# Splitting layer 2's last unit, carrying it into the next turn, and loading the top weights late

### Which function is being tuned?

```python
e = stack([tbl_f[ids[:, f]] for f in range(39)], axis=1)        # (1024, 39, 16)
x0, xk, direct = e, e, []
for idx, (W, b) in enumerate([(w0, b0), (w1, b1), (w2, b2)]):   # W: (39, fk, 128)
    z = relu(einsum('bhd,bkd,hks->bsd', x0, xk, W) + b[None, :, None])
    if idx != 2:
        xk = z[:, :64, :]; direct.append(z[:, 64:, :])
    else:
        direct.append(z)
z = concatenate(direct, axis=1).sum(-1)                          # (1024, 256)
h = concatenate([z, dense_ctx], axis=1)
h = maximum(h @ W_top1 + b_top1, 0); h = maximum(h @ W_top2 + b_top2, 0)
y = h @ W_top3
```

### Which lines change?

- Layer 2's unit 2e (three chunks) changes its kind from native to LATE: ScalarE makes its high parts, GpSimd its low parts, behind those of layer 1's unit 1d. It has its own tiles late_hi and late_lo.
- It is formed behind 1d instead of behind 1b, and its contraction, called 2g, moves into the next turn, behind 0b. The outputs and the sum of layer 2 follow one turn later. The first turn is taken out of the loops.
- The chunks of layer 2 are numbered anew: native 2c and 2a take chunks 11 to 18, and w2 has 11 split chunks instead of 8.
- For room in SBUF, w0 is staged in the products' ring, and the weights wt1 and wt2 of the top layers share the places of h1 and of the context; they are loaded near the end instead of at the start.

```diff
 UNITS = {
...
-    "2a": (NATIVE, 12, 16), "2b": (POOL, 0, 4), "2c": (NATIVE, 8, 12), "2d": (POOL, 4, 8),
-    "2e": (NATIVE, 16, C1 - 1), "2s": (STACKED, C1 - 1, C1),
+    "2a": (NATIVE, 15, C1 - 1), "2b": (POOL, 0, 4), "2c": (NATIVE, 11, 15), "2d": (POOL, 4, 8),
+    "2e": (LATE, 8, 11), "2s": (STACKED, C1 - 1, C1),
 }
-SPLIT = [3, 12, 8]
+
+UNITS["2g"] = UNITS["2e"]
+SPLIT = [3, 12, 11]
...
-          ["0a", "0b", "2b", "2a", "2c", "2d", "1a", "1b", "2e", "1c", "1d", "1e"],
+          ["0a", "0b", "2b", "2a", "2c", "2d", "1a", "1b", "1c", "1d", "2e", "1e"],
...
-         ["0b", "0a", "2a", "2c", "2b", "1a", "2d", "2e", "2s", "1b", "1c", "1e", "1d", "1s"],
-         ["2a", "2c", "2b", "2d", "2e", "2s"])
+         ["0b", "2g", "0a", "2a", "2c", "2b", "1a", "2d", "1b", "1c", "2s", "1e", "1d", "1s"],
+         ["2g", "2a", "2c", "2b", "2d", "2s", "2e"])
...
+            def late_low_parts(t):
+                pool.wait_ge(hi_ready, count(HIGHS, t, "2e", SPLIT_KINDS))
+                place = slot(t if t is END else 0, "2e")
+                nc.gpsimd.tensor_tensor(late_lo[:, :, :], prod[:, place, 0:UNIT - 1, :], late_hi[:, :, :].bitcast(F32), ALU.subtract
+                                        ).then_inc(late_lo_ready, 1)
...
                 low_parts(t, "1d")
+                late_low_parts(t)
                 gather(t + 4, half, 0, EARLY)
...
-            for i in range(3):
-                sp.dma_start(wt1c_sb[CTX * i:CTX * (i + 1)], wt1[2 * P:, :]).then_inc(top_loaded, 16)
-            for dst, src in ((wt1_sb[:], wt1[0:2 * P, :].rearrange("(c p) n -> p c n", p=P)),
-                             (wt2_sb[:], wt2.rearrange("(c p) n -> p c n", p=P)),
-                             (wt3_sb[:], wt3), (bt1_sb[:], bt1), (bt2_sb[:], bt2)):
+            for dst, src in ((wt3_sb[:], wt3), (bt1_sb[:], bt1), (bt2_sb[:], bt2)):
...
             sp.wait_ge(prod_ready, count(FORMED, TILES - 2, "2e"))
             for i in range(3):
-                sp.dma_start(ctx_sb[CTX * i:CTX * (i + 1)], ctx_t).then_inc(top_loaded, 16)
+                rows = slice(CTX * i, CTX * (i + 1))
+                sp.dma_start(ctx_sb[rows, :], ctx_t).then_inc(top_loaded, 16)
+                sp.dma_start(wt1c_sb[rows, :], wt1[2 * P:, :]).then_inc(top_loaded, 16)
+            sp.dma_start(wt1_sb, wt1[0:2 * P, :].rearrange("(c p) n -> p c n", p=P)).then_inc(top_loaded, 16)
+
+            sp.wait_ge(top_hi_ready, 2)
+            sp.wait_ge(top_lo_ready, 2)
+            sp.dma_start(wt2_sb, wt2.rearrange("(c p) n -> p c n", p=P)).then_inc(wt2_loaded, 16)
...
                 form(t, t + 1, 1 - half, "1a", x1)
                 form(t, t + 1, 1 - half, "1b", x1)
-                form(t, t, half, "2e", x2)
                 dve.wait_ge(x1_swapped, 4 * (t + 2))
                 form(t, t + 1, 1 - half, "1c", x1)
-                stacked_low_parts(t, "2s")
                 form(t, t + 1, 1 - half, "1d", x1)
                 low_parts(t, "1c")
+                form(t, t, half, "2e", x2)
                 form(t, t + 1, 1 - half, "1e", x1)
-                sum2(t)
...
+                stacked_low_parts(t, "2s")
+                if not first:
+                    sum2(t - 1)
...
-            def turn(t, last=False):
+            def turn(t, first=False, last=False):
                 high_parts(t, "0a")
                 outputs1(t, t)
                 high_parts(t, "2b")
+                if not first:
+                    outputs2(t, "2g", t - 1)
                 direct1(t)
                 factor1(t)
                 high_parts(t, "2d")
                 factor1_swapped()
                 direct0(t + 1)
                 high_parts(t, "1b")
-                high_parts(t, "2s")
                 high_parts(t, "1c")
                 high_parts(t, "1d")
-                outputs2(t, t)
+                high_parts(t, "2s")
+                late_high_parts(t)
                 if not last:
                     copy_rep(t + 2)
                 high_parts(t, "1s")
```

More of the change, by code:

```diff
@@ L42 @@
 UNIT = 4
-NATIVE, OWN, POOL, STACKED = range(4)
+NATIVE, OWN, POOL, STACKED, LATE = range(5)
+SPLIT_KINDS = (OWN, POOL, LATE)
 UNITS = {
@@ L77 @@
 FORMED = (["0a", "0b", "1a", "1b", "1c", "1d", "1e"],
-          ["0a", "0b", "2b", "2a", "2c", "2d", "1a", "1b", "2e", "1c", "1d", "1e"],
+          ["0a", "0b", "2b", "2a", "2c", "2d", "1a", "1b", "1c", "1d", "2e", "1e"],
           ["2b", "2a", "2d", "2c", "2e"])
 HIGHS = (["0a", "1b", "1c", "1d", "1s"],
-         ["0a", "2b", "2d", "1b", "2s", "1c", "1d", "1s"],
-         ["2b", "2d", "2s"])
+         ["0a", "2b", "2d", "1b", "1c", "1d", "2s", "2e", "1s"],
+         ["2b", "2d", "2s", "2e"])
 OWN_LOWS = (["0a", "1c", "1s"],
-            ["0a", "2s", "1c", "1s"],
+            ["0a", "1c", "2s", "1s"],
             ["2s"])
@@ L89, with count @@
 TAKEN = (["0a", "0b", "1a", "1b", "1c", "1e", "1d", "1s"],
-         ["0b", "0a", "2a", "2c", "2b", "1a", "2d", "2e", "2s", "1b", "1c", "1e", "1d", "1s"],
-         ["2a", "2c", "2b", "2d", "2e", "2s"])
+         ["0b", "2g", "0a", "2a", "2c", "2b", "1a", "2d", "1b", "1c", "2s", "1e", "1d", "1s"],
+         ["2g", "2a", "2c", "2b", "2d", "2s", "2e"])
 RING = 4
 POOL_RING = 2
-def count(steps, t, unit=None, kinds=range(4), ago=0):
+def count(steps, t, unit=None, kinds=range(5), ago=0):
     start, turn, end = steps
@@ L119 @@
 assert len(FORMED[1]) % RING == 0
-assert [UNITS[u][0] for u in FORMED[0][1 - RING:]] == [UNITS[u][0] for u in FORMED[1][1 - RING:]]
+assert slot(START, "1e") == slot(0, "1e")
 H1 = 512
@@ L125 @@
 CTX = 16
-TOP_LOADS = 11
+TOP_LOADS = 10
 WRITES = 3
@@ L156, in tower @@
         pool_hi = sb("pool_hi", [P, POOL_RING, UNIT, TILE], F32R)
+        late_hi = sb("late_hi", [P, UNIT - 1, TILE], F32R)
+        late_lo = sb("late_lo", [P, UNIT - 1, TILE], F32R)
         pool_lo = sb("pool_lo", [P, POOL_RING, UNIT, TILE], F32R)
@@ L160, in tower @@
         direct2 = sb("direct2", [P, TILE])
-        w0_sb = sb("w0_sb", [P, C0, SIZE])
+        w0_sb = sb("w0_sb", [P, C0 - SPLIT[0], SIZE])
         w1_sb = sb("w1_sb", [P, C1 - 1 - SPLIT[1], SIZE])
@@ L176, in tower @@
         z = sb("z", [P, 2, BATCH])
-        wt1_sb = sb("wt1_sb", [P, 2, H1])
-        wt1c_sb = sb("wt1c_sb", [3 * CTX, H1])
-        wt2_sb = sb("wt2_sb", [P, M1, H2])
         wt3_sb = sb("wt3_sb", [P, M2])
@@ L189, in tower @@
         w1_staged, w2_staged, w0b_staged = staged(0, P, SPLIT[1]), staged(1, P, SPLIT[2]), staged(2, P, C0)
-        ws_staged = staged(3, P, 2)
+        ws_staged = staged(3, P, 2 + C0)
+        w0a_staged = ws_staged[:, 2:, :]
+        ws_staged = ws_staged[:, 0:2, :]
         with ExitStack() as passing:
@@ L206, in tower @@
         h1 = sb("h1", [P, M1, BANK])
-        ctx_sb = sb("ctx_sb", [3 * CTX, BATCH])
+        ctx_or_wt2 = sb("ctx_or_wt2", [P, BATCH])
+        wt1_sb = h1[:, 0:2, :]
+        wt1c_sb = h1[0:3 * CTX, 2, :]
+        ctx_sb = ctx_or_wt2[0:3 * CTX, :]
+        wt2_sb = ctx_or_wt2[:, :].rearrange("p (c n) -> p c n", c=M1)
         h1_lo0 = sb("h1_lo0", [P, M1, BANK], F32R)
@@ L258, in tower @@
         top_loaded = sem("top_loaded")
+        wt2_loaded = sem("wt2_loaded")
         prod_ready = sem("prod_ready")
@@ L266, in tower @@
         used = {NATIVE: sem("native_used"), OWN: sem("own_used"), POOL: sem("pool_used"),
-                STACKED: sem("stacked_used")}
+                STACKED: sem("stacked_used"), LATE: sem("late_used")}
+        late_lo_ready = sem("late_lo_ready")
         x1_ready = sem("x1_ready")
@@ L301, in low_parts @@
                 i = POOL_LOWS[0 if t is START else 1].index(unit) % POOL_RING
-                pool.wait_ge(hi_ready, count(HIGHS, t, unit, (OWN, POOL)))
+                pool.wait_ge(hi_ready, count(HIGHS, t, unit, SPLIT_KINDS))
                 nc.gpsimd.tensor_tensor(pool_lo[:, i, 0:end - first, :], prod[:, slot(t, unit), 0:end - first, :],
@@ L372, in _ @@
                 low_parts(TILES - 2, unit)
+            late_low_parts(TILES - 2)
             for unit in POOL_LOWS[2]:
                 low_parts(END, unit)
+            late_low_parts(END)
         @block.sync
@@ L379, in _ @@
             sp.dma_start(offsets_sb[:], offsets).then_inc(ids_loaded, 16)
-            sp.dma_start(w0_sb[:], w0a).then_inc(w0_loaded, 16)
+            sp.dma_start(w0a_staged, w0a).then_inc(w0_loaded, 16)
             sp.dma_start(w0b_staged, w0b).then_inc(w0b_loaded, 16)
@@ L495, in _ @@
             dve.wait_ge(w0b_loaded, 16)
-            nc.vector.tensor_tensor(w0_sb[:], w0_sb[:], w0b_staged, ALU.add).then_inc(w0_ready, 1)
-            for i, (w, w_hi, w_lo) in enumerate(((w0_sb[:, 0:SPLIT[0], :], w0_hi[:], w0_lo[:]),
+            w0_staged = w0b_staged[:, 0:SPLIT[0], :]
+            nc.vector.tensor_tensor(w0_staged, w0a_staged[:, 0:SPLIT[0], :], w0_staged, ALU.add).then_inc(w0_ready, 1)
+            nc.vector.tensor_tensor(w0_sb[:], w0a_staged[:, SPLIT[0]:, :], w0b_staged[:, SPLIT[0]:, :], ALU.add
+                                    ).then_inc(w0_ready, 1)
```

(83 more changed lines are left out.)

### Where does the old version spend its time?

One profiled execution on the slowest core, in us unless ns is written; L12 is line 12 of the kernel. 1 busy time (PEld: TensorE's weight loads), 2 busy tenths in 40 slices (PEclk: granted clock), 3 DMA queues, 4 the chain that ended last, 5 costly groups with the idle time before them and its releaser, 6 DMA issues.

```text
span 1228.0 us, 14017 instructions
## 1 busy us (share of the span) xinstructions
PE 1195.4 (97%) x3894; PEld 731.6 (60%) x3894; DVE 1074.1 (87%) x695; ACT 781.4 (64%) x866; POOL 916.1 (75%) x457
## 2 busy tenths in 40 slices
PE   2899999999999999999999999999999999999999
PEld 1456666665666666566665666666556666665666
DVE  1789999999989999999999999999999999999973
ACT  1466666666666666666667666666766666676673
POOL 6687778778777877877787787778778778874540
PEclk9999999999999999999999999999999999999999
DMA  7997555566655456655556765555666555566000
GB/s 177 238 210 164 129 125 122 130 160 156 143 123 130 117 135 160 157 138 123 127 118 142 157 160 128 127 127 115 150 156 155 131 124 120 125 152 154 6 0 1
DMA packets 65547, 163.19 MB, mean 133 GB/s; under 512 B 20865, under 2 KB 38305, under 8 KB 53250
## 3 DMA queue, kind: packets, MB, share of 16 engines
q1 hardware_dynamic: 55298, 160.45, 54.9%
q0 software_dynamic: 10240, 2.64, 2.2%
HBM read 158.67 MB, written 4.20 MB: 133 GB/s over the span
## 4 chain that ended last, share of the span: by engine, by line
POOL 59%; issue 25%; PE 12%; DVE 1%; DMA 1%; ACT 1%; POOLq 0%; SPq 0%; DVEq 0%; ACTq 0%
POOL pool_lo L304 35%; POOL gathered L314 24%; PE ps L723 5%; PE ps L728 2%; PE ps L730 2%; PE ps L729 2%; DVE prod L537 1%; DMA x_rot<-x_rows 1%; PE ps L786 0%; ACT ps L821 0%; ACT pool_hi L824 0%; PE ps L788 0%; PE ps L787 0%; PE ps L796 0%; DMA gathered<-table,rows_sb 0%
## 5 line engine op out<-in xcount | busy, mean ns | idle before, releaser
L537 DVE TENSOR_TENSOR prod<-x_spread,ps 128x2048 f32<-128x2048 f32 (+1 forms) x416 | 723.3, 1790 | 101.0 <-ACT ps L821 72.5
L304 POOL TENSOR_TENSOR pool_lo<-prod,pool_hi 128x2048 fp32r<-128x2048 f32 x128 | 588.3, 4610 | 191.1 <-ACT pool_hi L824 190.7
L723 PE MATMUL ps<-prod,w_sb 128*128 128x512 f32 x1408 | 631.1, 593 | 0.5 <-DVE prod L537 0.5
L723 PEld LDWEIGHTS ps<-prod,w_sb 128*128 128x128 f32 x1408 | 266.5, 189 | 275.4 <-issue 252.0
L314 POOL DMA_INDIRECT gathered<-table,rows_sb x320 | 324.7, 1015 | 84.5 <-issue 79.0
L821 ACT ACTIVATE ps<-ps,b_sb 32x512 f32<-32x512 f32 (+1 forms) x384 | 248.1, 646 | 133.0 <-PE ps L713 114.8
L824 ACT ACTIVATE pool_hi<-prod 128x2048 fp32r<-128x2048 f32 x128 | 245.0, 1914 | 132.6 <-DVE prod L537 132.6
L728 PE MATMUL ps<-pool_lo,w_hi 128*128 128x512 f32 x512 | 230.3, 450 | 4.6 <-POOL pool_lo L304 0.8
L729 PE MATMUL ps<-pool_hi,w_lo 128*128 128x512 f32 x512 | 200.1, 391 | 0.0
L730 PE MATMUL ps<-pool_hi,w_hi 128*128 128x512 f32 x512 | 200.0, 391 | 0.0
L824 ACT ACTIVATE own_hi<-prod 128x1536 fp32r<-128x1536 f32 x64 | 108.7, 1698 | 83.7 <-DVE prod L537 83.7
(11 more groups left out here) (61 smaller groups left out, 457.8 us busy)
## 6 DMA issues: line engine op xcount, KB each, us to landing
x_spread<-x_rows SPq DMA_DIRECT2D x256, 256.0 KB, 5.8
x_rot<-x_rows SPq DMA_DIRECT2D x32, 768.0 KB, 8.0
x_rot<-x_rows SPq DMA_DIRECT2D x32, 576.0 KB, 5.2
x_spread<-x_rows SPq DMA_DIRECT2D x128, 128.0 KB, 2.8
x_rot<-x_rows SPq DMA_DIRECT2D x32, 256.0 KB, 8.4
x_rep<-x_rows SPq DMA_DIRECT2D x32, 192.0 KB, 2.9
x_rot<-x_rows SPq DMA_DIRECT2D x32, 192.0 KB, 5.3
gathered<-table,rows_sb POOLq DMA_INDIRECT x320
```

The source lines that it names most:

```text
L304: nc.gpsimd.tensor_tensor(pool_lo[:, i, 0:end - first, :], prod[:, slot(t, unit), 0:end - first, :], pool_hi[:, i, 0:end - first, :].bitca ...
L537: last = nc.vector.tensor_tensor(prod[0:rows, slot(t, unit), c - first:c - first + m, :], left(rows, c, m), right(rows, c, m), ALU.mult)
L723: mm = nc.tensor.matmul(out_ps, w_native[rows, c - native_first, :], prod[rows, slot(t, unit), c - first, :], start=begin, stop=finish)
```

### How long did it take before?

| what | value |
|---|---|
| median of 3 runs | 1229.17 us (1227.15 to 1231.46) |
| the profiled execution's own time | 1229.84 us |
| span of the profiled execution | 1228.0 us |
| PE (TensorE matmul) busy | 1195.4 us, 97% |
| DVE (VectorE) busy | 1074.1 us, 87% |
| POOL (GpSimd) busy | 916.1 us, 75% |
| ACT (ScalarE) busy | 781.4 us, 64% |
| DMA | 133 GB/s over the span |
| chain that ended last | POOL 59%, issue 25%, PE 12% |

### What happened to the run time?

Change in run time: +5.8%.

The changed kernel takes 1300.63 us (median of 4 runs, 1298.97 to 1301.37) against 1229.29 us before: 1.0578 of the time, 95% interval 1.0557 to 1.0600. It is 71 us slower, and lies far outside the predicted range.

A forecast was written before the change was run, and what follows sets the result against it. The prediction took TensorE to bound the kernel in steady state, busy 97% of the span. Its terms summed as 1229 - 16 - 6 + 3 = 1210 us, range 1202 to 1222 us.

The forecast's parts named there:

- VectorE's work is unchanged: VectorE over a turn: the prediction claimed its work stays as before and gave it no term in the sum.
- the saving on TensorE: TensorE per turn: three native chunks become split, 3 x (0.86 - 0.69), about 0.5 us; 16 us over 32 tiles.
- TensorE's waits would shrink: TensorE before two layer 2 units: of some 0.4 us of waits per turn, half won, 6 us over 31 turns.
- The counter-case: GpSimd overruns the turn, waits for ScalarE's high parts staying at 2 us: turn 36.5 us, kernel 1246 us; slower 0.06.
- GpSimd's sum: GpSimd per turn: 31.1 us plus 3.4 us for the late low part, 34.5 us; claimed to fit about 35.1 us.
- The end: Kernel's end: first top layer's weights come behind the late unit, so ScalarE's copies start some 3 us later; costs 3 us.

### Why was the prediction wrong?

The forecast was 1210 us, 19 us faster than before; measured were 1300.6 us, 71 us slower.

**The main cause: an instruction of VectorE that reads two operands from SBUF stands still while GpSimd subtracts.** In the changed kernel VectorE's low part of unit 1c, which reads both its operands from SBUF, is issued while GpSimd makes the low part of 1b. It takes 4.98 us instead of 2.28 us, ending 2.14 us after GpSimd's does, and the turn takes 38.12 us instead of 35.95 us. With nothing changed but that instruction's second operand, read from PSUM instead of SBUF (its values are then wrong, its size and waits the same), it took 2.29 us in the midst of GpSimd's work, the turn 36.19 us and the kernel 1239.8 us instead of 1300.6 us. So 61 of the 71 us lost come back when this one instruction no longer stands still (the lock, below). In another order of TensorE's work (layer 2's unit 2b before 2c) it began only 0.5 us before GpSimd's end and took 2.65 us, again ending 2.16 us after it. That its tiles lie elsewhere is not the reason: made behind 2e, in the same tiles, where GpSimd was 0.07 us from its end, it took 2.29 us. The Trainium skill states such a lock in "SBUF — State Buffer", section "SBUF: two separate sides": VectorE, with two inputs in SBUF, and a GpSimd instruction that reads SBUF share a pair of ports, whoever starts first keeps it for the whole instruction, and the other "fully blocks". The traces agree for two subtractions: 2.14 us behind GpSimd's end is about the 2.28 us of the instruction alone, and the products with one operand in PSUM keep 2.28 us throughout.

**The step that failed: "VectorE's work is unchanged".** The prediction counted VectorE's instructions, which are the same, and took their durations from the trace before. That low part was short before since, with 2e and the stacked low part formed ahead of it, it fell into GpSimd's wait of 1.86 us for ScalarE. The change moved both behind it. For this instruction nothing changed but its place in time, and 2.28 us became 4.98 us, with three more items of a turn (2e, 1e, the stacked low part) queued behind. TensorE stood 1.9 us a turn in front of layer 2's stacked unit, until its low part was there. The prediction's terms give a turn of 35.95 - 0.5 - 0.2 = 35.2 us (it wrote 35.1); of the 2.9 us between that and 38.12 us this wait makes up 1.9 us.

**Right in size, without effect: the saving on TensorE.** Three native chunks of two passes at 0.43 us became split ones of three at 0.23 us. At these pitches TensorE's matmuls of a turn come to 35.0 us (19 native chunks and 26 split ones, with four stacked matmuls) instead of 35.6 us. These are sums of pitches, not a measured saving. But the turn is no longer TensorE's: it stands 3.1 us idle in 38.12 us.

**Wrong: that TensorE's waits would shrink.** The forecast counted 0.4 us of them in a turn, before layer 2's units 2b and 2d, and won half, 6 us in all. Both are gone in the changed kernel: its weight loads wait for GpSimd's low parts 26 times in 1000 us, once a turn, instead of 56 times, and that once is in another place. Two other waits have come, 1.2 us together where the forecast left 0.2 us; this is the other 1.0 us of the 2.9 us, and it stays with the lock off 1c. The first is in front of layer 1's unit 1b. With the late contraction ahead of 2b, TensorE takes 2b later, and ScalarE's high part of 1b must wait for that, as there are only two places for GpSimd's high parts. With 1c from PSUM the timeline shows the chain: TensorE's last matmul of 2b is the releaser of ScalarE's high part of 1b, GpSimd waits for this, and TensorE for GpSimd (timeline, then the table of waits with the total in 1000 us, the times and the longest):

```profile
624.51 1.91 ACT L875 ACTIVATE pool_hi<-prod 128x2048 fp32r<-128x2048 f32 x1 [1.66 <-PE ps L773]
...
626.50 4.61 POOL L316 TENSOR_TENSOR pool_lo<-prod,pool_hi 128x2048 fp32r<-128x2048 f32 x1 [0.78 <-ACT pool_hi L875]
```

```profile
PEld ps L771 <- POOL pool_lo L316: 25.6, 27, 1.0
...
PEld ps L765 <- ACT direct L872: 15.5, 28, 0.6
```

By the starts of TensorE's matmuls the first costs 0.8 us of a turn (the table counts the wait of its weight load). The second row is the other new wait, 0.4 us by the starts: unit 2a, the first of the next sum of layer 2, must wait until ScalarE has read the sum that the carried unit has just completed, and ScalarE makes 2b's high part first. Together they are the 1.2 us by which 36.19 us exceeds TensorE's 35.0 us. The attempt to confirm the first, TensorE taking 2b before 2c, made VectorE wait 1.95 us for a place in the ring of products instead and ended at a turn of 37.2 us. So these two are read from the trace and not shown by a run.

**The counter-case named GpSimd, but the wrong mechanism.** The prediction's way to a slower kernel was GpSimd overrunning the turn: 36.5 us and 1246 us. GpSimd's sum was forecast as 34.5 us, and with 1c from PSUM it fits in 36.19 us with waits left. When two thirds of the new low part were left out, 2.2 us of it in a turn, the kernel stayed at 1302.4 us, against 1300.6 us with all of it. What hurt here is when GpSimd works, not how much. Its room is small, though: with VectorE's low part of 1c moved behind 2e, the instruction was short again (2.285 us), but each of VectorE's two low parts then held a gather (2.88 and 2.30 us instead of 0.95 us), GpSimd waited for nothing, and the turn of 37.2 us was its own sum (37.3 us): 1269.1 us.

**The end: forecast 3 us, measured about 4.9 us.** The last turn to layer 1's final outputs is 3.55 us longer than a turn, where before it was 0.43 us shorter than one. In it ScalarE waits 1.46 us for the late weights and 1.32 us for the last contraction of the carried unit (timeline after). The rest is another 0.9 us (47.6 against 46.7 us).

### What carries over to other kernels?

When a change moves the order of work on VectorE or GpSimd, list for each of VectorE's instructions whether both its inputs are in SBUF, and lay these against GpSimd's busy stretches in the new order. A duration read from a trace holds only for its neighbourhood: an instruction that was short in GpSimd's wait may double beside GpSimd's work. The same applies to a wait that a plan means to use up: ask what else ran inside it, and whether it could run elsewhere.

### What did the runs show of the hardware beyond that?

VectorE's low part holds GpSimd's gathers too. With layer 2's unit 2b taken by TensorE before 2c, a gather (an indirect transfer) issued 0.65 us after the start of VectorE's low part of 1c took 2.83 us; issued 0.71 us after the start of the same instruction with one operand in PSUM it took 0.96 us. In the changed kernel it took 2.84 us and ended 0.84 us after VectorE's low part. The kernel before had a small case of it already: under the low part of 0a a gather took 1.60 us and ended 0.82 us after it. The other way round nothing was held: a gather that had begun 0.63 us before VectorE's low part kept its 0.96 us, and the low part its 2.28 us. The Trainium skill, "SBUF — State Buffer", section "SBUF: two separate sides", tells of descriptors that GpSimd can't write while VectorE runs a copy in a two-port mode; here a float32 subtraction of two SBUF operands did the same. Where both of VectorE's low parts met a gather, it cost GpSimd 1.9 and 1.3 us of a turn (2.88 and 2.30 us instead of 0.95 us). What it costs the kernel depends on the rest: with 2b before 2c the kernel took 1270.1 us with that gather held and 1270.2 us without.
